# Idle TensorE products in the front of an expert-routed FFN, and a new order of its gathers, level counts and copy

### What does this kernel compute?

```python
# x (8,512,512), 4096 tokens of 512; N = 4096, E = 8, C = N/E = 512, F = 512
xr = rotate(x)                               # quaternion rotation, one 4x4 matrix for each of 128 positions
probs = softmax(xr @ gate_w.T)
order = argsort(-probs); csum = cumsum(p_sorted)
k_idx = first(csum >= 0.9)                   # experts up to the threshold
R = p_sorted - rank (assigned), -1e9 (not)   # scattered back to (N, E)
keep = the first C tokens of argsort(-R) for each expert
scores = where(assigned & keep, probs, 0)
h = gelu(einsum('nd,efd->enf', xr, w1))
y = einsum('ne,end->nd', scores, einsum('enf,edf->end', h, w2))
return x + y
```

### Which lines change?

TensorE gets products on a zeroed tile (`blank`) or on constants, into banks that nobody reads (`keep_clock`): 13 before the first gate product, two after several steps of the first chunks, 7 behind the last level count but one, and more around the slot tables. The level count of chunk 2 goes ahead of the last `count_ahead`, the count of chunk 3 ahead of a fold that it followed. VectorE centres the next chunk before it writes the float32 keys of this one. GpSimd gathers the rows of experts 0 and 1 before it waits for the probabilities' store. The first three quarters of x are copied to the output where the whole was; the last quarter and the spare rows are copied after expert 1's rows have landed.

```diff
@@ -52,6 +52,7 @@
 ZW = 3 * E
 UNASSIGNED = 16.0
 SPARE = CAP
+EARLY = 3 * N // 4
 NEPS = 1e-8
 THRESHOLD = 0.9
 KEY_ULP = 2.0 ** -24
@@ -216,7 +217,7 @@
         squares, roots = sem("squares"), sem("roots")
         rot_ready, diag_ready, fold_mm = sem("rot_ready"), sem("diag_ready"), sem("fold_mm")
         gate_folded, parts_mm, parts_ev, logits_mm = sem("gate_folded"), sem("parts_mm"), sem("parts_ev"), sem("logits_mm")
-        dve_step = sem("dve_step")
+        dve_step, blank_ready = sem("dve_step"), sem("blank_ready")
         centred, exped, prob_ready = sem("centred"), sem("exped"), sem("prob_ready")
         ahead_ready, rank_mm = sem("ahead_ready"), sem("rank_mm")
         lev_ready, lev_mm = sem("lev_ready"), sem("lev_mm")
@@ -270,11 +271,14 @@
             load_w1(1)
             load_w2(0)
 
-            sp.dma_start(out_d[0:N, :], x_d).then_inc(out_base, 16)
-            sp.dma_start(out_d[N:N + SPARE, :], x_d[0:SPARE, :]).then_inc(out_base, 16)
+            sp.dma_start(out_d[0:EARLY, :], x_d[0:EARLY, :]).then_inc(out_base, 16)
             sp.wait_ge(prob_ready, len(CHUNKS))
             sp.dma_start(probs_d.rearrange("(p n) o -> p (n o)", p=P),
                          probs[:, :, :].rearrange("p t e -> p (t e)")).then_inc(probs_out, 16)
+            for s in range(S4):
+                sp.wait_ge(xg_in[1][s], 16)
+            sp.dma_start(out_d[EARLY:N, :], x_d[EARLY:N, :]).then_inc(out_base, 16)
+            sp.dma_start(out_d[N:N + SPARE, :], x_d[0:SPARE, :]).then_inc(out_base, 16)
             for e in range(1, E):
                 load_w2(e)
                 if e + 1 < E:
@@ -284,6 +288,8 @@
 
         @block.gpsimd
         def _(pool):
+            nc.gpsimd.memset(after[0][:, 0, :], 0.0).then_inc(blank_ready, 1)
+
             def gather_x(e):
                 pool.wait_ge(gath_ready, e + 1)
                 if e >= 2:
@@ -317,11 +323,11 @@
                     pool.indirect_dma_start(xg[E % 2][:, s, :], None, out_d,
                                             bass.IndirectOffsetOnAxis(scat[:, LAST, s:s + 1], 0)).then_inc(xg_in[E % 2][s], 16)
 
-            pool.wait_ge(probs_out, 16)
             gather_x(0)
             gather_x(1)
+            pool.wait_ge(probs_out, 16)
             gather_scores(0)
-            pool.wait_ge(out_base, 32)
+            pool.wait_ge(out_base, 48)
             for e in range(E):
                 if e == LAST:
                     gather_sums()
@@ -641,7 +647,6 @@
                 then(nc.vector.scalar_tensor_tensor(key[:, sl], rbank[b][:, 0:w * E].rearrange("p (t e) -> p t e", e=E), 1.0,
                                                     probs[:, sl, 0:E], ALU.add, ALU.subtract))
                 then(nc.vector.tensor_tensor(key16[:, :, :], key[:, sl], left[:, :, :], ALU.max))
-                nc.vector.tensor_tensor(key[:, sl], key[:, sl], left[:, :, :], ALU.max).then_inc(key_ready, 1)
                 if c == 0:
                     dve.wait_ge(ca_in, 16)
                 if c >= 2:
@@ -651,18 +656,19 @@
                                         key16[:, :, :].unsqueeze(2).to_broadcast([P, w, TL, E]), ALU.is_gt).then_inc(lev_ready, 1)
                 dve.wait_ge(lev_ready, c + 1)
 
+            def close_keys(c):
+
+                sl = slice(*CHUNKS[c])
+                nc.vector.tensor_tensor(key[:, sl], key[:, sl], left[:, :, :], ALU.max).then_inc(key_ready, 1)
+                dve.wait_ge(key_ready, c + 1)
+
             centre(0)
-            assign(0)
-            order_keys(0)
-            centre(1)
-            assign(1)
-            order_keys(1)
-            centre(2)
-            assign(2)
-            centre(3)
-            order_keys(2)
-            assign(3)
-            order_keys(3)
+            for c in range(len(CHUNKS)):
+                assign(c)
+                order_keys(c)
+                if c + 1 < len(CHUNKS):
+                    centre(c + 1)
+                close_keys(c)
 
             table = lambda k, r: cgv(k)[:, r * KT:(r + 1) * KT]
             dve.wait_ge(cg_in, 16)
@@ -811,10 +817,11 @@
                     last = nc.tensor.transpose(x0bank(s)[:, j, :], xg[0][:, s, j * P:(j + 1) * P], ident)
                 last.then_inc(xt_mm, 1)
 
-            def keep_clock(n):
-
+            def keep_clock(n, spare, blank=None):
+
+                at, row = (cav("ones"), chv("iota")) if blank is None else (blank[:, 0:P], blank)
                 for _ in range(n):
-                    nc.tensor.matmul(cbank[1][:, :], cav("ones"), chv("iota"), start=True, stop=True)
+                    nc.tensor.matmul(spare[:, :], at, row, start=True, stop=True)
 
             def split_product(dst, ah, al, bh, bl, first, last):
 
@@ -918,6 +925,9 @@
                 for q in range(q0, q1):
                     fold(q // C4, q % C4)
 
+            blank = after[0][:, 0, :]
+            pe.wait_ge(blank_ready, 1)
+            keep_clock(13, kbank, blank)
             pe.wait_ge(gate_folded, 1)
             for c in range(len(CHUNKS)):
                 gate(2 * c)
@@ -925,19 +935,26 @@
                     pe.wait_ge(cf_in, 16)
                 if c >= 2:
                     count_levels(c - 2)
+                else:
+                    keep_clock(2, kbank, blank)
                 logits_by_token(2 * c)
                 if c == 1:
                     pe.wait_ge(ca_in, 16)
                 if c >= 1:
                     count_ahead(c - 1)
+                else:
+                    keep_clock(2, kbank, blank)
                 gate(2 * c + 1)
+                keep_clock(2, kbank, blank)
                 logits_by_token(2 * c + 1)
+            count_levels(2)
+            keep_clock(7, kbank, blank)
+            count_ahead(3)
             pe.wait_ge(diag_ready, C4)
             pe.wait_ge(w1_in[0], 16)
             pe.wait_ge(centred, len(CHUNKS) - 1)
             folds(0, 2)
-            count_ahead(3)
-            count_levels(2)
+            count_levels(3)
 
             def turn_keys(h):
 
@@ -947,18 +964,18 @@
 
             turn_keys(0)
             turn_keys(1).then_inc(key_mm, 1)
-            folds(2, 3)
-            count_levels(3)
             pe.wait_ge(ch_in, 16)
             for r in range(ROUNDS):
-                folds(3 + 2 * r, min(5 + 2 * r, C4 * C4))
+                folds(2 + 2 * r, 4 + 2 * r)
                 pe.wait_ge(cnt_v, r + 1)
                 pe.wait_ge(cnt_a, r + 1)
                 nc.tensor.matmul(cbank[r % 2][:, 0:KT], chv("chunks"), cnt[:, r % 2, :],
                                  start=True, stop=True).then_inc(cnt_mm, 1)
+            keep_clock(2, nbank)
             pe.wait_ge(base_ready, 1)
             nc.tensor.matmul(kbank[:, 0:E], edge[:, 1:2].to_broadcast([P, P]), cgv("sel"),
                              start=True, stop=True).then_inc(tb_mm, 1)
+            keep_clock(5, nbank)
 
             def count_before(n, e0, e1):
 
@@ -978,12 +995,13 @@
 
             pe.wait_ge(w1_rot, C4)
             count_before(0, 0, 2)
+            keep_clock(2, cbank[1])
             slot_rows(0)
-            keep_clock(4)
+            keep_clock(9, cbank[1])
             slot_rows(1)
-            keep_clock(3)
+            keep_clock(8, cbank[1])
             transpose_x0(0)
-            keep_clock(2)
+            keep_clock(3, cbank[1])
             transpose_x0(1)
             count_before(1, 2, E)
             transpose_x0(2)
```

### Where does the old version spend its time?

The page is one execution under the profiler, slowest core; times in us unless marked ns, Lnnn a source line. Parts: engine busy times, 40 slices in busy tenths (PEclk is TensorE's granted clock), DMA queues, the critical chain, the costliest instruction groups (busy, mean ns, idle before and its releaser), DMA issues.

```text
span 272.3 us, 3926 instructions
## 1 busy us (share of the span) xinstructions
PE 239.2 (88%) x1396; PEld 186.2 (68%) x1396; DVE 199.1 (73%) x430; ACT 150.0 (55%) x275; POOL 137.9 (51%) x104
## 2 busy tenths in 40 slices
PE   0888587845998999999999999999999999999980
PEld 0566352222797788888888888888888888888760
DVE  4178769998688977997797799779879966942230
ACT  5341008873457746865774686577468648735100
POOL 0000000005787487578748757874975782387631
PEclk9999979995899999999999999999999999999997
DMA  6999999962676469559956965985696492263521
GB/s 213 425 424 422 478 395 347 312 227 78 191 273 208 76 134 285 162 60 265 227 104 127 290 167 55 244 243 104 121 296 177 48 214 50 26 79 52 160 110 39
DMA packets 12771, 53.81 MB, mean 198 GB/s; under 512 B 2752, under 2 KB 3136, under 8 KB 9536
## 3 DMA queue, kind: packets, MB, share of 16 engines
q1 hardware_dynamic: 4496, 35.72, 37.1%
q0 software_dynamic: 8256, 17.85, 32.7%
HBM read 44.78 MB, written 18.22 MB: 231 GB/s over the span
## 4 chain that ended last, share of the span: by engine, by line
PE 73%; DMA 14%; DVE 4%; issue 3%; ACT 2%; POOLq 0%; POOL 0%; SPq 0%; DVEq 0%
PE bank L821 21%; PE bank L823 20%; PE bank L822 20%; DMA probs_scratch<-probs 10%; PE bank L804 4%; PE bank L881 4%; DMA region<-in_xt 2%; DMA xg<-in_x,gath 1%; PE bank L811 1%; PE bank L891 1%; PE bank L897 1%; DVE w1rot L503 1%; ACT hf L404 1%; PE bank L905 0%; DVE xg L627 0%
## 5 line engine op out<-in xcount | busy, mean ns | idle before, releaser
L308 POOL DMA_INDIRECT out<-ysb,scat x32 | 63.1, 1972 | 43.8 <-ACT ysb L385 33.1
L503 DVE SCALAR_TENSOR_TENSOR w1rot<-w1raw,rot,w1rot 128x512 f32<-128x512 f32 x84 | 63.2, 752 | 5.3 <-issue 2.2
L821 PE MATMUL bank<-xh,w1h 128*128 128x512 f32 (+1 forms) x144 | 53.2, 370 | 0.4 <-issue 0.4
L823 PE MATMUL bank<-xh,w1l 128*128 128x512 f32 (+1 forms) x144 | 52.7, 366 | 0.0
L822 PE MATMUL bank<-xl,w1h 128*128 128x512 f32 (+1 forms) x144 | 52.7, 366 | 0.0
L292 POOL DMA_INDIRECT xg<-in_x,gath x16 | 18.0, 1125 | 68.1 <-DMA probs_scratch<-probs 63.4
L821 PE MATMUL bank<-w2h,hh 128*128 128x512 f32 x128 | 51.6, 403 | 0.0
L823 PE MATMUL bank<-w2h,hl 128*128 128x512 f32 x128 | 50.0, 391 | 0.0
L822 PE MATMUL bank<-w2l,hh 128*128 128x512 f32 x128 | 49.9, 390 | 0.0
L532 DVE TENSOR_TENSOR hl<-hf,hh 128x512 fp32r<-128x512 f32 x32 | 22.0, 689 | 28.8 <-ACT hh L376 24.7
L372 ACT ACTIVATE hf<-bank 128x512 f32<-128x512 f32 x32 | 19.1, 598 | 37.1 <-PE bank L823 32.0
(11 more groups left out here) (131 smaller groups left out, 329.9 us busy)
## 6 DMA issues: line engine op xcount, KB each, us to landing
region<-in_xt SPq DMA_DIRECT2D x8, 1024.0 KB, 7.8
w1raw<-in_w SPq DMA_DIRECT2D x8, 1024.0 KB
w2raw<-in_w SPq DMA_DIRECT2D x8, 1024.0 KB
score<-probs_scratch,pidx POOLq DMA_INDIRECT x32
out<-ysb,scat POOLq DMA_INDIRECT x32, 6.0
probs_scratch<-probs SPq DMA_DIRECT2D x1, 384.0 KB, 27.9
ch<-in_ch SPq DMA_DIRECT2D x1, 320.5 KB, 7.7
xg<-in_x,gath POOLq DMA_INDIRECT x16
```

The costliest lines, as they stand in the source:

```text
L308: pool.indirect_dma_start(out_d, bass.IndirectOffsetOnAxis(scat[:, e, s:s + 1], 0), ysb[:, s, :], None, compute_op=ALU.add if e < LAST els ...
L503: ins = nc.vector.scalar_tensor_tensor(dst, w1raw[:, e % 2, i, :], rot[:, j, i:i + 1], dst, ALU.mult, ALU.add)
L821: nc.tensor.matmul(dst, ah, bh, start=first, stop=False)
L823: return nc.tensor.matmul(dst, al, bh, start=False, stop=last)
```

### What were the times without the change?

| | before |
|---|---|
| time, median of 3 (range) | 276.14 us (275.15 to 279.3) |
| profiled execution | 274.1 us, span 272.3 us |
| busy share of the span | TensorE 88%, VectorE 73%, ScalarE 55%, GpSimd 51% |
| TensorE busy from 90 to 262 us | 171.96 of 172.00 us |
| granted TensorE clock, 36 to 38 us / 60 to 70 us / 90 to 262 us | 0.55 / 0.50 / 1.00 |
| copy of x: issued at, from issue to landing | 22.0 and 22.7 us, 37.5 to 39.9 us |
| VectorE: row indices of the first expert done | 61.97 us |
| GpSimd: first instruction of a gather | 63.84 us |

### What was predicted before the run?

A serial front before expert products at 71.72 us was taken as the bound; three terms, with transposes' perhaps 0.7 us mostly absorbed, summed to 8 us, products near 63.7 us, giving 268 us, range 265.4 to 271.5 us.

### What happened to the run time?

Faster: a run takes 2.5% less time than it did.

| | before | after |
|---|---|---|
| time, median of 10 (range) | 276.34 us (274.71 to 279.3) | 271.1 us (267.13 to 273.34) |
| ratio, 95% interval | | 0.9749 (0.9677 to 0.9822) |
| profiled execution, its span | 274.1 us, 272.3 us | 271.13 us, 269.3 us |

The kernel is faster by 5.2 us of the medians, within the range that was forecast; the interval of the ratio leaves open whether it is by more than 2%. The ratio leaves out executions more than 1.5% above the fastest of their kernel, so it is not the quotient of the two medians. The two traces differ by less, 3.0 us: the trace of the kernel before lies 2.2 us under its median, the trace after at its own. First the page after: span, TensorE's line of busy time, and from the 40 slices TensorE's busy share, its granted clock and the DMA engines.

What follows compares the result with a forecast made beforehand.

Steps and rivals of the forecast that it cites:

- 3.3 us at the last chunk: Front, gate products and VectorE: early groups at full clock and keys closed behind the next centring save about 3.3 us together.
- 1.7 more from the last level count: Front, last count of levels: placed ahead of folds and at full clock, it is worth about 1.7 us more.
- row indices near 56.8 us: End of the front: seven rounds keep their length, so row indices come 5 us earlier than 61.80 us.
- 1.5 from the first two gate groups: Start of the front: the two groups before the first probabilities, at full clock, give back about 1.5 us.
- 0.3 at each of three waits for ScalarE: Front, VectorE: closing the keys behind the next centring hides some 0.3 us of each of three waits.
- about 2 us more: Row gathers, begun at 63.84 us behind the probabilities' store, now wait for the indices alone: about 2 us more.
- Worth what it takes off that start: Expert products: TensorE almost never idles from their start at 71.72 us, so the change gains what that start moves earlier.
- The rival, that the late quarter of the copy holds up the first scatters and the second expert's weights: First scatters and second expert's loads held back beyond the front's gains: some 10 us, about 278 us; slower chance 0.02.

### Why was the prediction right in the time and wrong in two of its steps?

**The main cause of the gain.** Two things moved together. The front became 5.2 us shorter (row indices at 56.60 us instead of 61.80), and the row gathers could follow it, because they no longer waited for the store of the probabilities, which had stood behind a 9 MB copy of x in the same queue (now three quarters of x). With that copy issued whole again and that wait put back, and the idle products and the new order kept, the kernel took 278.06 us against 276.06 us for the kernel before (ratio 1.0014, 0.9944 to 1.0084): all of the gain, whose ratio is 0.9749 (0.9677 to 0.9822) and was 0.9825 (0.9742 to 0.9907) on another chip, is gone. In that run the row indices were ready at 56.77 us and the first gather began at 63.93.

Of the two edits that free the gathers, the smaller copy is enough by the trace: the changed kernel's store lands at 54.0 us, before the indices, so the wait for it, had it stayed in its place, would have been over. No run has the smaller copy with the wait in its old place. With the whole copy in front and only the wait moved, the first gather began at 57.47 us but its rows took 6.8 us to the first transpose instead of 3.5, expert products began at 68.55 us instead of 65.57 on that chip, and the time was 1.3 us longer, within the noise (ratio 0.9851, 0.9755 to 0.9947).

**The front: right in its sum, not in its parts.** The forecast was 3.3 us at the last chunk, 1.7 more from the last level count, and row indices near 56.8 us. Measured are 3.4 us (VectorE's last levels at 32.88 us instead of 36.29), 1.7 more (count used at 34.70 instead of 39.83), and 56.60 us. But the parts named for the 3.3 us, 1.5 from the first two gate groups and 0.3 at each of three waits for ScalarE, add up to 2.4. The traces show 1.8 us from the two groups (VectorE's first work at 11.07 us instead of 12.87) and 1.7 us less waiting of VectorE for TensorE (0.34 us instead of 0.70, 0.15 and 1.23). Closing the keys behind the next centring brought nothing: VectorE's waits for ScalarE add up to 1.10 us, where they were 0.96. So that the 3.3 us came out is in part luck.

A good half of it is shown to be the idle products'. With those of the front left out, the first gate groups took 1.94 us again instead of 1.08, VectorE waited 2.18 us for the last level count instead of 0.37, the indices came 2.8 us later and the kernel took 277.13 us against 274.55 on one chip. The Trainium skill, page "TensorE: Matmul & The Clock Gate", section "What's actually happening", says that the array's clock is throttled by default and that activity releases it; the traces agree: behind idle products the first gate groups take 1.08 us, without them the first five take 1.94, and the later ones, with the engine busy before them, take 1.08 in either kernel. The idle products around the slot tables do less: with 9 instead of 36, the transposes ran at half clock and expert products began 0.8 us later after the first gather, but 274.68 us against 274.55 shows nothing of it.

**The copy and the wait, put at "about 2 us more": right as the last term, far too small as the edits' worth.** That was the gap between indices and first gather in the kernel before (61.80 to 63.84 us); it shrank to 0.46 us, so the term measured 1.6. As the worth of the two edits it is off by three times: with them taken back the store lands when the whole copy is through, at 63.65 us though it was issued 3.1 us earlier, the first gather begins 7.2 us after the indices, and the 5 us of the front are lost as well. Expert products then start at 72.29 us instead of 64.17. The forecast doesn't say that the shorter front is worth nothing without these edits.

**"Worth what it takes off that start": wrong.** The forecast for the start of expert products was 63.7 us and they began at 64.17, 7.55 earlier than before. But the total took it that this arrives at the end whole, because TensorE is almost never idle from there on. By the medians 5.2 us arrived of the 8.1 forecast, and by the two traces 3.0 of 7.55; the time of 271.1 us is within the range by 0.4 us. ScalarE's first gelu began 4.2 us after the end of the products that it needs, TensorE was busy only 2.15 of the 4 us from 70 us on, and its clock was at half from 74 to 80 us. In three more kernels, on another chip and with one trace each, moving either the probabilities' gathers or the second expert's row gathers out of that stretch went with a delay of 1.4 us, moving both with 0.0. The kernel before can have the delay too: in a second trace of it, of an unusually long execution (281.69 us), the gelu was 2.7 us late, and the first probabilities' gather began at 74.73 us, before those products ended at 75.20. In its first trace, from which the forecast was worked out, the gelu was 0.1 us late and that gather began at 76.72 us, after it. So the forecast rests on a trace in which these transfers happened to come late.

How much of the missing 2.9 us is this delay stays open. In the kernel that gathers the probabilities later, the second layer started 5.0 us earlier than in the changed kernel's first trace, but VectorE's work for the second expert then held TensorE up, and the span was only 0.8 us shorter; in the one that moves both kinds, ScalarE waited 8.0 us for the probabilities. What is shown is that time won at the start of the expert products is in part lost again within the first two experts.

**The rival, that the late quarter of the copy holds up the first scatters and the second expert's weights: did not happen.** GpSimd waited 9.6 us for that copy, until 82.68 us, and then made four gathers first, so that the scatter began at 88.23 us, 1.1 us after its output was ready; but that is earlier than the 90.31 of before, and the split of the second expert's w2 began at 90.63 us where it began at 93.62.

**What stays open.** Which mechanism delays TensorE's signals while GpSimd's transfers run. The runs show the connection, not the means; and the first trace of the kernel before had the second expert's row gathers beside the first products with almost no delay, where they alone went with 1.4 us in the changed kernel.

### What carries over to other kernels?

When a small transfer that gates the path sits behind a large one in a queue, its landing is a floor: here, speeding up what comes ahead of it won nothing until the large one was cut, and the worth of cutting it was the whole distance to the floor after the other edits, not the gap seen before them. Idle products paid where TensorE's products were on the path at half clock; elsewhere, leave them uncounted until a run shows them in the time. Add up the parts of a term before trusting it. And take a second trace of the kernel before, one near its median, before assuming that what is won at a stage's start arrives at its end.

### What did the runs show of the hardware?

**The end in a TensorE record is not the moment that others learn of it.** The first gelu of ScalarE, which waits for its products' signal alone, started 4.2 and 4.9 us after the recorded end of the last of them in two traces of the changed kernel, 0.1 and 2.7 us in two of the kernel before, and 0.0 us when GpSimd's gathers were moved elsewhere. The Trainium skill, page "Perfetto Trace Analysis", section "Tensor Engine Instruction (MATMUL, LD_WEIGHTS)", says that the end is an estimate from the instruction's size, and that the semaphore is updated only once PSUM has acknowledged the writes. The traces agree that the two can lie apart by microseconds; they don't show where the time is spent.

**A GpSimd gather can wait out a long VectorE operation.** In the trace after, the first probabilities' gather takes 1.89 us where the next takes 0.94; it begins 1.3 us into the split of w2 on VectorE. The gather before it, which begins together with that operation, takes 0.95. GpSimd's timeline, then VectorE's:

```profile
66.19 0.95 POOL L298 DMA_INDIRECT region<-in_x,gath  x1 [0.30 <-issue]
67.44 1.89 POOL L306 DMA_INDIRECT score<-probs_scratch,pidx  x1 [0.30 <-issue]
69.64 0.94 POOL L306 DMA_INDIRECT score<-probs_scratch,pidx  x1 [0.30 <-issue]
```

```profile
66.18 2.33 DVE L522 TENSOR_TENSOR w2l<-w2raw,w2h 128x2048 fp32r<-128x2048 f32 x1
```

In the kernel before it is a row gather that takes 2.82 us, from 73.59, beside the same operation at 73.32 us. The Trainium skill, page "SBUF — State Buffer", section "SBUF: two separate sides", says that VectorE and GpSimd share a pair of ports under an exclusive lock, held for a whole instruction; that VectorE takes it in a 2-port mode, or with two SBUF inputs against a GpSimd operation that reads SBUF; and that in the 2-port mode GpSimd can't write DMA descriptors meanwhile. The traces agree that such a gather is held until the operation is over: both last until 0.8 us after its end (68.51 and 75.59 us). The operation has two inputs in SBUF; which of the two cases it is, no run shows.

**The clock can fall between gate groups.** When the changed kernel was run once more, the fifth group took 1.62 us after a wait of 1.80 us for its load; in its first trace, where the wait was 0.51 us, it took 1.08. The row is of TensorE's timeline in the second run, and below it stand the stretches around it (columns as above):

```profile
18.19 1.62 PE L888 MATMUL bank<-region,gfold 128*32 128x128 f32 x32 [1.80 <-DMA region<-in_xt]
```

```profile
16.00:18.00 2.00, 0.39 (x2) 0.14 (x1) 1.64 (x6) 0.27 (x2) 0.00 (x0) 1.00 0.97 401
18.00:20.00 2.00, 1.81 (x34) 1.43 (x35) 1.83 (x6) 0.15 (x1) 0.00 (x0) 0.64 1.04 438
20.00:22.00 2.00, 2.00 (x19) 1.74 (x18) 0.78 (x2) 0.13 (x1) 0.00 (x0) 0.50 0.99 418
```

The granted clock falls from 1.00 to 0.64 and 0.50, half clock, after a stretch in which TensorE was busy 0.39 of 2 us. Behind it VectorE waited 1.34 us for TensorE, and the row indices came at 57.93 us instead of 56.60: idle products ahead of a group did not cover a load that came late.
